# Contraction over 128 rows for the spread and bias products, and gate logits with the tokens stationary

## The chip, the cores and the metric

The kernel runs on one core of one Trainium2 chip. The metric is the device time of one execution in microseconds (us), lower is better. The core has five engines that run side by side and wait for one another by semaphores: TensorE (PE, matrix products; its weight loads are listed apart as PEld), VectorE (DVE), ScalarE (ACT), GpSimd (POOL) and SyncE (SP, which issues DMAs here).

## What is computed

The reference has two residual blocks over x of shape (16, 128, 256), that is 16 batches of 128 tokens with 256 channels. The first is a gated long convolution; the second is a mixture of 8 experts, of which each token takes two:

```
x = x + xattn(ctx, ctx, layernorm(x), ssm_kernel, D, 8)      # causal convolution along 256, 16 heads of 8
t = layernorm(x).reshape(2048, 256)
logits = t @ w_gate                                          # 8 experts
top-2 of softmax(logits); combine = one_hot * softmax of the two weights
for e in range(8):
    h = gelu(t @ W1[e] + b1[e])                              # 128 hidden units
    out = out + combine[:, e:e+1] * (h @ W2[e] + b2[e])
x = x + out
```

## The kernel before

The 16 batches go in G = 4 groups of GB = 4 (512 tokens a group). The convolution is a product with a Toeplitz matrix per head: `convolve(g, s)` multiplies step s of group g (2 heads) on TensorE in plain f32, VectorE multiplies by the normed input and folds (`attend`, `fold`), GpSimd forms the pairs before (`pairs`) and finishes the folds (`folds`). The result is transposed back on TensorE (`attention_T`) and added to x (`residual`). Then come the second norm (VectorE statistics, GpSimd power, ScalarE scaling), transposes (`normed_T`), and the split of the normed tokens into a high and a low fp32r part, `xh` (ScalarE) and `xl` (VectorE, `lows`).

A product in full precision is three fp32r products, high by high, high by low, low by high (`product`, lines 271 to 276). They serve the up projection (`up`: 6 products of 512 columns for an expert) and the down projection (`outputs`: for each of 4 token tiles 3 products of 256 columns for an expert, all 8 experts accumulated in one PSUM tile, and at last the bias).

Three places of the expert block matter here.

**Spread.** `spread(n, e)` (L331) writes the combine weight of expert e for 512 tokens onto all 128 partitions: a selection matrix `pickr` is stationary, `cT` moves, and the contraction goes over 16 rows, `cT[0:2 * E, :]`. VectorE then multiplies it into the gelu output (`weigh`, L762).

**Bias.** At the end of a token tile, `matmul(o, cT[:, tok], b2r[:])` (L353) adds the combined bias. The contraction goes over `CR = P // 2` = 64 rows. `cT` is copied by ScalarE from the transposed combine weights (`combine`, L537).

**Logits.** `logits_T` (lines 381 to 387) makes the logits transposed, 8 experts by 512 tokens, with the gate weight of 8 columns stationary: 6 products. ScalarE copies them to `lT` (L519). `logits` (lines 389 to 395) transposes them with a plain f32 product against an 8 by 8 identity, a contraction over 8 rows; the trace has 8 instructions for the 4 tiles. VectorE's `router_max` (L703) reads the logits from PSUM and begins the router, a chain of some 20 small instructions with two powers on GpSimd.

The order of work is written out by hand for each engine in a function `iteration(t, prev, tail, nxt)`: group t's convolution tail, norm, router and first experts, the remaining experts of group t - 1, and the start of the convolution of group t + 1. On TensorE the order around the logits is: `outputs` of tile 0, `logits_T(t)`, `convolve(t+1, 3)`, `logits(t)`, `outputs` of tiles 1 to 3, `convolve(t+1, 4)`, `up` of experts 0 to 2, `combine_T`, `up` of expert 3, `spread` of experts 0 and 1, `convolve(t+1, 5)`; then, in the next call, `spread` and `up` alternate with `convolve` 6 and 7, with `spread` 6 and 7 after `attention_T`. On VectorE it is: `lows`, `attend` 2 and 3, `finish` of tile 0, router, `finish` of tiles 1 to 3, `attend` 4, `weigh` 0, `attend` 5, `weigh` 1. Groups 1 and 2 run in a hardware loop (`Fori(1, G - 1)`); the other calls and `last_group`, which does the last group's remaining experts, are written out. Each engine executes its list in order, so an instruction that waits holds back all that follows on its engine.

Of the kernel before, what the change touches and what calls it, by code (L numbers as in the profile page):

```python
# [18 lines left out]
B, HD, L = 16, 128, 256  # L19
H, DH = 16, 8  # L20
E, I = 8, 128
P = 128
GB = 4
G = B // GB
NC = L // P
CB = NC * GB
TOK = GB * P
# [5 lines left out]
HALF = H // 2  # L33
RING = 4
ZW = 72
CR = P // 2
EPS = 1e-5
EULER = 2.718281828459045

# [1 line left out]
def block_kernel(nc, x, k_src, toep_src, d_src, wgate, w1, b1t, w2, b2, out):  # L41
    F32 = mybir.dt.float32
    F32R = mybir.dt.float32r
    ALU = mybir.AluOpType
    ACT = mybir.ActivationFunctionType
    AX = mybir.AxisListType.X

    ctx = ExitStack()
    with ctx:
        def sb(name, shape, dt=F32):  # L50
            return ctx.enter_context(nc.sbuf_tensor(name, shape, dt))
# [4 lines left out]
        def sem(name):  # L56
            return ctx.enter_context(nc.semaphore(name))
# [5 lines left out]
        w2h = sb("w2h", [P, E, L], F32R)  # L63
        w2l = sb("w2l", [P, E, L], F32R)
        wg_sb = sb("wg_sb", [P, NC, E])
        wgh = sb("wgh", [P, NC, E], F32R)
        wgl = sb("wgl", [P, NC, E], F32R)
        b1_sb = sb("b1_sb", [P, E])
        b2_sb = sb("b2_sb", [CR, L])
        b2r = sb("b2r", [CR, L], F32R)  # L70
        d_sb = sb("d_sb", [P, H])
        ident = sb("ident", [P, P])
        ones = sb("ones", [P, P])
        rank_sb = sb("rank_sb", [P, GB, E])
        half = sb("half", [P, GB])
        euler = sb("euler", [P, GB])
        pick = sb("pick", [2 * E, E, P])
        pickr = sb("pickr", [2 * E, E, P], F32R)

        x_sb = sb("x_sb", [P, B, L])  # L80
        xn = sb("xn", [P, GB, L])
# [14 lines left out]
        xn2 = sb("xn2", [P, GB, L])  # L96
        xh = sb("xh", [P, NC, TOK], F32R)
        xl = sb("xl", [P, NC, TOK], F32R)
        lT = sb("lT", [E, TOK])
        lmax = sb("lmax", [P, GB])  # L100
        lsub = sb("lsub", [P, GB, E])
        lexp = sb("lexp", [P, GB, E])
# [17 lines left out]
        comb = sb("comb", [P, GB, E])  # L120
        combh = sb("combh", [P, GB, E], F32R)
        comb2 = sb("comb2", [P, GB, 4, P // 4])
        cT = sb("cT", [CR, TOK], F32R)

        hg = sb("hg", [P, RING, TOK])
        hw = sb("hw", [P, RING, TOK])
# [53 lines left out]
        x2T_ps = sem("x2T_ps")  # L180
        xh_ok = sem("xh_ok")
        xl_ok = sem("xl_ok")
        lT_ps = sem("lT_ps")
        lT_ok = sem("lT_ok")
        logit_ps = sem("logit_ps")
        route = sem("route")
        lexp_ok = sem("lexp_ok")
# [14 lines left out]
        MOMENTS = 5  # L202
        PARTS = 4
        LOW_POOL = 4
        ROUTE_MAX, ROUTE_SECOND, ROUTE_PAIR = 2, 8, 14
        ROUTE = 24

        def after(eng, s, value):

            if not isinstance(value, int) or value > 0:  # L210
                eng.wait_ge(s, value)
# [58 lines left out]
        def _(pe):  # L270
            def product(o, parts, start, stop):

                (ah, al), (bh, bl) = parts
                nc.tensor.matmul(o, ah, bh, start=start, stop=False)  # L274
                nc.tensor.matmul(o, ah, bl, start=False, stop=False)  # L275
                return nc.tensor.matmul(o, al, bh, start=False, stop=stop)  # L276

            def inputs_T(n):

                after(pe, lT_ok, n - 1)  # L280
                after(pe, cT_ok, n - 1)
                for b in range(GB):
                    pe.wait_ge(xn_ok, n * GB + b + 1)
                    for c in range(NC):
                        t = nc.tensor.transpose(tr_ps[c][:, b * P:(b + 1) * P],  # L285
                                                xn[:, b, c * P:(c + 1) * P], ident[:])
                        if b == GB - 1:
                            t.then_inc(xnT_ps, 1)
# [34 lines left out]
            def spread(n, e):  # L323

                if e == 0:
                    pe.wait_ge(cT_ok, n + 1)
                if e >= 2:
                    pe.wait_ge(hw_ok, n * E + e - 1)
                else:
                    after(pe, out_ok, n * GB + e - 1)  # L330
                nc.tensor.matmul(ob_ps[e % 2][:], pickr[:, e, :], cT[0:2 * E, :],  # L331
                                 start=True, stop=True).then_inc(cb_ok, 1)

            def outputs(n, t, experts, last=False):
# [43 lines left out]
                        if b == GB - 1:  # L378
                            t.then_inc(x2T_ps, 1)

            def logits_T(g):

                pe.wait_ge(xl_ok, (g + 1) * NC)
                for c in range(NC):
                    m = product(tr_ps[0][0:E, :], ((wgh[:, c, :], wgl[:, c, :]), (xh[:, c, :], xl[:, c, :])),
                                c == 0, c == NC - 1)
                m.then_inc(lT_ps, 1)

            def logits(g):

                pe.wait_ge(lT_ok, g + 1)
                for t in range(GB):
                    m = nc.tensor.matmul(tr_ps[1][:, t * E:(t + 1) * E], lT[:, t * P:(t + 1) * P], ident[0:E, 0:E],
                                         start=True, stop=True)
                m.then_inc(logit_ps, 1)

            def iteration(t, prev, tail, nxt):
# [35 lines left out]
                if tail:  # L433
                    if not prev:
                        pe.wait_ge(high_ok, PARTS)
                        pe.wait_ge(low_ok, 1)
                    logits_T(t)
                if nxt:
                    convolve(t + 1, 3, not tail)
                if prev and not nxt:  # L440
                    outputs(n, 1, range(LOW_POOL, E))
                if tail:
                    logits(t)
                if prev:
                    for tile in range(1 if nxt else 2, GB):
                        outputs(n, tile, range(LOW_POOL, E))
# [40 lines left out]
        def _(act):  # L487
# [22 lines left out]
            def normed(g):  # L510

                after(act, x2T_ps, g * NC)
                norm(g, xn2, rs2, sh2, shift2, xn2_ok)
                after(act, m1_ok, g * E)
                for c in range(NC):
                    act.wait_ge(x2T_ps, g * NC + c + 1)
                    nc.scalar.copy(xh[:, c, :], tr_ps[c][:]).then_inc(xh_ok, 1)
                act.wait_ge(lT_ps, g + 1)
                nc.scalar.copy(lT[:], tr_ps[0][0:E, :]).then_inc(lT_ok, 1)  # L519

            def gelu(n, e):

# [11 lines left out]
            def combine(n):  # L534

                act.wait_ge(cT_ps, n + 1)
                nc.scalar.copy(cT[:], tr_ps[1][0:CR, :]).then_inc(cT_ok, 1)  # L537

            def router(n):

# [37 lines left out]
            inputs(0, 1)  # L578
            norm1(1)
            act.wait_ge(w_in, WEIGHTS)  # L580
            for dst, src in ((wgh, wg_sb[:]), (w1h, w1_raw), (w2h, w2_raw), (b2r, b2_sb[:])):
                nc.scalar.copy(dst[:], src).then_inc(high_ok, 1)
            iteration(0, False, True, True)
            with nc.scalar.Fori(1, G - 1) as t:
                iteration(t, True, True, True)
# [9 lines left out]
        def _(dve):  # L595
# [99 lines left out]
            def wide(ap):  # L695
                return bass.AP(tensor=ap.tensor, offset=ap.offset, ap=[*ap.ap[:2], [0, E]])

            def router_max(n):

                step = stepper(n, 0)  # L700
                lg = tr_ps[1][:, 0:GB * E].rearrange("p (t e) -> p t e", t=GB)
                dve.wait_ge(logit_ps, n + 1)
                step(nc.vector.reduce_max(lmax[:], lg, AX))  # L703
                done = step(nc.vector.tensor_tensor(lsub[:], lg, wide(lmax[:]), ALU.subtract), wait=False)
                assert done == ROUTE_MAX

            def router_top(n):
# [63 lines left out]
            def weight_low(part, full, high, highs):  # L771

                dve.wait_ge(high_ok, highs)
                nc.vector.tensor_tensor(part, full, high.bitcast(F32), ALU.subtract).then_inc(low_ok, 1)
# [21 lines left out]
            def iteration(t, prev, tail, nxt):  # L796
# [30 lines left out]
                if prev:  # L827
                    for e in range(LOW_POOL, E):
                        low(n, e)
                elif tail:  # L830
                    weight_low(wgl[:], wg_sb[:], wgh[:], 1)
                    weight_low(w2l[:], w2_raw, w2h[:], 3)
                if tail:
                    lows(t)
                if tail and not prev:
                    weight_low(b2r[CR // 2:], b2_sb[CR // 2:], b2r[CR // 2:], 4)
                if nxt:
                    attend(t + 1, 2)
                    attend(t + 1, 3)
# [212 lines left out]
```

## Time and profile before

| quantity | value |
|---|---|
| median of 3 runs | 239.29 us (238.87 to 240.34) |
| span of the profiled execution, first to last instruction | 237.1 us |
| PE busy | 204.3 us, 86% of the span |
| PEld busy | 154.6 us, 65% |
| DVE busy | 187.9 us, 79% |
| POOL busy | 129.5 us, 55% |
| ACT busy | 87.1 us, 37% |
| mean granted TensorE clock | 0.978 |

The profile shows one execution. No time is given for that execution beyond its span, so the span is the time that a trace argument can be made against; the median of the runs lies 2.2 us above it. Busy is the share of time in which an engine has an instruction under way; the end of a matrix product is modelled, and products overlap, so the distance from one start to the next says more than a product's own duration. The chain of work is followed back from the last instruction: at each step to what released it, or to the instruction before it on its engine.

### The profile page before, as it was taken

To read this page: it belongs to the slowest core of one execution; us is meant where nothing else is said; L and a number is where in the kernel's file an instruction comes from. 1 tells how busy PE (TensorE), PEld (TensorE's weight loads), DVE (VectorE), ACT (ScalarE), POOL (GpSimd) and SP (SyncE) were. 2 spreads that over 40 slices of the span, in tenths; PEclk is the share of its full clock that TensorE was granted. 3 is DMA by queue.
4 is the path that set the end of the run, shared out by engine and by line. 5 is a ranking of instruction groups with operands and counts; after the bars stand their busy time and mean duration, and the time that the engine had idled before them with its cause. 6 is when DMAs were issued, how large, how long until landed. Compare 5 with 4: busy or idle time off the path is not lost.

```text
span 237.1 us, 3509 instructions
## 1 busy us (share of the span) xinstructions
PE 204.3 (86%) x1048; PEld 154.6 (65%) x1048; DVE 187.9 (79%) x466; ACT 87.1 (37%) x160; POOL 129.5 (55%) x153
## 2 busy tenths in 40 slices
PE   0197666494989999989999999899999999999995
PEld 0074445262856568959766679688776797866784
DVE  5889998999888998998949989998479873723711
ACT  2270603130244374622243574141444363355500
POOL 6884887697545787625435994546345620307000
PEclk9999999959799999999999999999999999999999
DMA  6999120020002000000140000001000000100011
GB/s 226 373 347 292 38 66 0 3 68 0 0 0 66 6 0 0 3 0 24 66 133 0 0 0 0 0 1 65 25 0 0 0 4 22 44 22 3 0 44 44
DMA packets 9900, 11.77 MB, mean 50 GB/s; under 512 B 1120, under 2 KB 8352, under 8 KB 9888
## 3 DMA queue, kind: packets, MB, share of 16 engines
q1 hardware_dynamic: 9360, 11.10, 14.4%
q10 hardware_dynamic: 528, 0.52, 0.7%
q8 instruction: 6, 0.10, 0.2%
q14 instruction: 6, 0.05, 0.1%
HBM read 9.52 MB, written 2.10 MB: 49 GB/s over the span
## 4 chain that ended last, share of the span: by engine, by line
PE 43%; DVE 36%; issue 9%; POOL 6%; ACT 3%; DMA 2%; DVEq 1%; ACTq 0%; POOLq 0%
DVE z L657 10%; PE m_ps L274 6%; DVE z L640 5%; PE m_ps L275 5%; PE m_ps L276 5%; PE y_ps L300 4%; DVE z L647 4%; DVE st L610 4%; PE ob_ps L331 3%; POOL z L921 2%; DVE xl L787 2%; PE y_ps L301 2%; PE tr_ps L274 2%; PE ob_ps L274 2%; PE tr_ps L367 2%
## 5 line engine op out<-in xcount | busy, mean ns | idle before, releaser
L300 PE MATMUL y_ps<-kv,toep 128*128 128x320 f32 x128 | 51.1, 483 | 8.9 <-DVE z L647 7.8
L657 DVE TENSOR_TENSOR z<-z 128x512 f32<-128x512 f32 x64 | 50.1, 788 | 0.1
L921 POOL TENSOR_TENSOR z<-z 128x128 f32<-128x128 f32 x32 | 19.8, 620 | 42.8 <-DVE z L657 42.8
L914 POOL TENSOR_TENSOR kv<-kx 128x640 f32<-128x640 f32 x32 | 41.8, 1309 | 0.0
L762 DVE TENSOR_TENSOR hw<-hg,ob_ps 128x512 f32<-128x512 f32 x32 | 21.2, 680 | 17.2 <-PE ob_ps L331 15.0
L526 ACT ACTIVATE hg<-m_ps,b_sb 128x512 f32<-128x512 f32 x32 | 21.9, 696 | 32.9 <-PE m_ps L276 32.9
L640 DVE TENSOR_TENSOR z<-y_ps,qx 128x320 f32<-128x320 f32 x64 | 30.8, 481 | 4.0 <-PE y_ps L301 3.2
L301 PEld LDWEIGHTS y_ps<-kv,toep 128*128 128x128 f32 x128 | 26.0, 203 | 11.6 <-issue 2.4
L300 PEld LDWEIGHTS y_ps<-kv,toep 128*128 128x128 f32 x128 | 21.8, 202 | 16.7 <-issue 7.6
L532 ACT CAST hh<-hw 128x512 fp32r<-128x512 f32 x32 | 19.6, 627 | 28.5 <-DVE hw L762 28.4
L301 PE MATMUL y_ps<-kv,toep 128*128 128x160 f32 x128 | 29.2, 311 | 0.0
L274 PE MATMUL m_ps<-xh,w1h 128*128 128x512 f32 x64 | 27.6, 432 | 0.0
L932 POOL TENSOR_TENSOR hl<-hw,hh 128x512 fp32r<-128x512 f32 x16 | 21.0, 1330 | 7.8 <-ACT hh L532 7.8
L276 PE MATMUL m_ps<-xh,w1l 128*128 128x512 f32 x64 | 25.3, 395 | 0.0
L275 PE MATMUL m_ps<-xl,w1h 128*128 128x512 f32 x64 | 25.2, 394 | 0.0
L503 ACT ACTIVATE xn<-x_sb,sh,rs 128x256 f32<-128x256 f32 (+1 forms) x32 | 16.6, 590 | 16.3 <-POOL sh L897 16.0
L647 DVE TENSOR_TENSOR z<-y_ps,qx 128x192 f32<-128x192 f32 x64 | 22.0, 343 | 0.0
L927 POOL TENSOR_TENSOR o_sb<-z 128x128 f32<-128x128 f32 x32 | 19.0, 592 | 2.7 <-POOL z L921 0.3
L895 POOL TENSOR_TENSOR rs<-mo,half 128x4 f32<-128x4 f32 x8 | 8.8, 1103 | 13.5 <-DVE mo L618 13.5
L274 PE MATMUL m_ps<-w2h,hh 128*128 128x256 f32 x48 | 14.6, 304 | 1.5 <-DVE hl L768 1.5
L274 PEld LDWEIGHTS m_ps<-xh,w1h 128*128 128x128 f32 x64 | 12.0, 188 | 5.8 <-issue 3.5
L285 PE MATMUL tr_ps<-ident,xn 128*128 128x128 f32 x32 | 5.2, 314 | 11.1 <-ACT xn L503 11.1
(124 smaller groups left out, 409.1 us busy)
## 6 DMA issues: line engine op xcount, KB each, us to landing
kx<-k SPq DMA_DIRECT2D x8, 384.0 KB, 3.1
toep<-ssm SPq DMA_DIRECT2D x4, 512.0 KB, 8.5
out<-x_sb SPq DMA_DIRECT2D x16, 128.0 KB, 1.7
x_sb<-x SPq DMA_DIRECT2D x1, 1024.0 KB, 12.7
hw<-w SPq DMA_DIRECT2D x2, 512.0 KB, 11.5
hg<-w SPq DMA_DIRECT2D x1, 1024.0 KB, 5.2
x_sb<-x ACTq DMA_DIRECT2D x1, 512.0 KB, 4.0
x_sb<-x SPq DMA_DIRECT2D x1, 512.0 KB, 7.3
```

The source lines that it names most:

```text
L274: nc.tensor.matmul(o, ah, bh, start=start, stop=False)
L275: nc.tensor.matmul(o, ah, bl, start=False, stop=False)
L276: return nc.tensor.matmul(o, al, bh, start=False, stop=stop)
L300: nc.tensor.matmul(yp[:, 0:2 * n], toep[:, h, 0:P], k, start=True, stop=False)
L301: nc.tensor.matmul(yp[:, n:2 * n], toep[:, h, P:2 * P], k[:, 0:n], start=False, stop=True).then_inc(y_ok, 1)
L526: nc.scalar.activation(hg[:, e % RING, :], m1_ps[e % 2][:], ACT.Gelu, bias=b1_sb[:, e:e + 1], scale=1.0).then_inc(gelu_ok, 1)
L640: nc.vector.tensor_tensor(rows[:, :, 0:NPAIR].rearrange("p c (d i) -> p c d i", d=ND), yv, q_far, ALU.mult)
L647: nc.vector.tensor_tensor(mirror, yv[:, :, 1:ND - 1, :], q_near, ALU.mult).then_inc(z_ok, 1)
L657: nc.vector.tensor_tensor(zz[:, :, 0:n], zz[:, :, 0:n], zz[:, :, n:2 * n], ALU.add).then_inc((fold1, fold2)[k], 1)
L762: nc.vector.tensor_tensor(hw[:, e % RING, :], hg[:, e % RING, :], ob_ps[e % 2][:], ALU.mult).then_inc(hw_ok, 1)
L914: nc.gpsimd.tensor_tensor(dst, near, far, ALU.mult).then_inc(kv_ok, 1)
L921: nc.gpsimd.tensor_tensor(zz[:, :, 0:8], zz[:, :, 0:8], zz[:, :, 8:16], ALU.add).then_inc(fold3, 1)
```

## The change

`CR` becomes 128, so `cT`, `b2_sb` and `b2r` have 128 rows (the host repeats the bias 16 times instead of 8), `pick` and `pickr` have 128 rows of which rows 16 to 127 are zero, and both the spread and the bias products contract over 128 rows. Rows of `cT` that hold no weight are zero.

The two gate weight tiles become one, `wgr`, with the high and the low half side by side. The transposed logits, their copy and the transposes back are gone. Instead each token tile is stationary: for a tile two products of `xh` with 16 moving columns (both halves of the gate weight) and two of `xl` with 8 (the high half), 16 products for a group, issued where `logits_T` stood. VectorE adds the two halves with one more reduction (`reduce_sum` into `lg_sb`) ahead of the router's maximum, and the router's semaphore counts move by one. TensorE no longer waits for the copy in `inputs_T`.

```diff
-CR = P // 2
+CR = P
+QR = P // 4
...
-        wgh = sb("wgh", [P, NC, E], F32R)
-        wgl = sb("wgl", [P, NC, E], F32R)
+        wgr = sb("wgr", [P, NC, 2, E], F32R)
...
-        pick = sb("pick", [2 * E, E, P])
-        pickr = sb("pickr", [2 * E, E, P], F32R)
+        pick = sb("pick", [P, E, P])
+        pickr = sb("pickr", [P, E, P], F32R)
...
-        cT = sb("cT", [CR, TOK], F32R)
+        cT = sb("cT", [P, TOK], F32R)
...
             def inputs_T(n):
-                after(pe, lT_ok, n - 1)
                 after(pe, cT_ok, n - 1)
...
-                nc.tensor.matmul(ob_ps[e % 2][:], pickr[:, e, :], cT[0:2 * E, :],
+                nc.tensor.matmul(ob_ps[e % 2][:], pickr[:, e, :], cT[:],
                                  start=True, stop=True).then_inc(cb_ok, 1)
...
-            def logits_T(g):
+            def logits(g):
                 pe.wait_ge(xl_ok, (g + 1) * NC)
-                for c in range(NC):
-                    m = product(tr_ps[0][0:E, :], ((wgh[:, c, :], wgl[:, c, :]), (xh[:, c, :], xl[:, c, :])),
-                                c == 0, c == NC - 1)
-                m.then_inc(lT_ps, 1)
-            def logits(g):
-                pe.wait_ge(lT_ok, g + 1)
                 for t in range(GB):
-                    m = nc.tensor.matmul(tr_ps[1][:, t * E:(t + 1) * E], lT[:, t * P:(t + 1) * P], ident[0:E, 0:E],
-                                         start=True, stop=True)
+                    tok = slice(t * P, (t + 1) * P)
+                    o = t * 2 * E
+                    for c in range(NC):
+                        nc.tensor.matmul(tr_ps[1][:, o:o + 2 * E], xh[:, c, tok],
+                                         wgr[:, c].rearrange("p r e -> p (r e)"), start=c == 0, stop=False)
+                    for c in range(NC):
+                        m = nc.tensor.matmul(tr_ps[1][:, o:o + E], xl[:, c, tok], wgr[:, c, 0],
+                                             start=False, stop=c == NC - 1)
                 m.then_inc(logit_ps, 1)
...
-                    logits_T(t)
+                    logits(t)
...
-                if tail:
-                    logits(t)
...
-                act.wait_ge(lT_ps, g + 1)
-                nc.scalar.copy(lT[:], tr_ps[0][0:E, :]).then_inc(lT_ok, 1)
...
-                nc.scalar.copy(cT[:], tr_ps[1][0:CR, :]).then_inc(cT_ok, 1)
+                nc.scalar.copy(cT[:], tr_ps[1][:]).then_inc(cT_ok, 1)
...
-                lg = tr_ps[1][:, 0:GB * E].rearrange("p (t e) -> p t e", t=GB)
+                lg = tr_ps[1][:, 0:GB * 2 * E].rearrange("p (t r e) -> p t e r", t=GB, r=2)
                 dve.wait_ge(logit_ps, n + 1)
-                step(nc.vector.reduce_max(lmax[:], lg, AX))
-                done = step(nc.vector.tensor_tensor(lsub[:], lg, wide(lmax[:]), ALU.subtract), wait=False)
+                step(nc.vector.reduce_sum(lg_sb[:], lg, AX))
+                step(nc.vector.reduce_max(lmax[:], lg_sb[:], AX))
+                done = step(nc.vector.tensor_tensor(lsub[:], lg_sb[:], wide(lmax[:]), ALU.subtract), wait=False)
```

## Rows read from the trace of the kernel before

**Rows 1.** Page, chain that ended last: shares of the span by engine.

```profile
PE 43%; DVE 36%; issue 9%; POOL 6%; ACT 3%; DMA 2%; DVEq 1%; ACTq 0%; POOLq 0%
```

**Rows 2.** Chain in order of time, second loop turn: start us, us, what.

```profile
103.44 0.40 PE tr_ps L274
...
122.94 0.06 DVE z L640
...
153.44 0.40 PE tr_ps L274
```

**Rows 3.** Timeline around a spread: start us, us, engine, line, operation.

```profile
133.28 0.19 PEld L276 LDWEIGHTS m_ps<-xh,w1l 128*128 128x128 f32 x1
133.51 0.39 PE L276 MATMUL m_ps<-xh,w1l 128*128 128x512 f32 x1
133.82 0.18 PEld L331 LDWEIGHTS ob_ps<-cT,pickr 16*128 16x128 f32 x1 [0.36 <-issue]
133.83 0.49 PE L331 MATMUL ob_ps<-cT,pickr 16*128 16x512 f32 x1
...
134.59 0.39 PE L275 MATMUL m_ps<-xl,w1h 128*128 128x512 f32 x1
...
134.81 0.39 PE L276 MATMUL m_ps<-xh,w1l 128*128 128x512 f32 x1
```

**Rows 4.** Timeline of PE around a bias product.

```profile
110.87 0.28 PE L276 MATMUL ob_ps<-w2h,hl 128*128 128x256 f32 x1
111.08 0.38 PE L353 MATMUL ob_ps<-b2r,cT 64*128 64x256 f32 x1
...
111.61 0.28 PE L275 MATMUL ob_ps<-w2l,hh 128*128 128x256 f32 x1
111.73 0.29 PE L276 MATMUL ob_ps<-w2h,hl 128*128 128x256 f32 x1
```

**Rows 5.** Timeline of PE around the logits of group 1.

```profile
100.01 0.43 PE L301 MATMUL y_ps<-kv,toep 128*128 128x160 f32 x2
...
100.41 0.28 PE L275 MATMUL m_ps<-w2l,hh 128*128 128x256 f32 x1
...
103.44 0.40 PE L274 MATMUL tr_ps<-xh,wgh 128*8 128x512 f32 x1 [0.27 <-DVE xl L787]
...
104.83 0.70 PE L300 MATMUL y_ps<-kv,toep 128*128 128x320 f32 x2
...
106.18 0.43 PE L301 MATMUL y_ps<-kv,toep 128*128 128x160 f32 x2
106.54 1.05 PE L393 MATMUL tr_ps<-ident,lT 8*128 8x8 f32 x8
...
107.75 0.28 PE L275 MATMUL m_ps<-w2l,hh 128*128 128x256 f32 x1
```

**Rows 6.** Timeline of DVE from the logits to the first weigh.

```profile
105.84 0.49 DVE L640 TENSOR_TENSOR z<-y_ps,qx 128x320 f32<-128x320 f32 x1 [0.20 <-PE y_ps L301]
...
116.11 0.22 DVE L749 TENSOR_TENSOR comb<-comb,combh 128x64 f32<-128x64 f32 x1
...
121.76 0.69 DVE L762 TENSOR_TENSOR hw<-hg,ob_ps 128x512 f32<-128x512 f32 x1 [2.84 <-PE ob_ps L331]
```

**Rows 7.** Timeline of DVE around the start of the next group's convolution.

```profile
137.91 0.49 DVE L640 TENSOR_TENSOR z<-y_ps,qx 128x320 f32<-128x320 f32 x1 [0.28 <-POOL o_sb L927]
...
139.45 1.28 DVE L677 TENSOR_TENSOR x_sb<-x_sb,tr_ps 128x512 f32 x2
```

**Rows 8.** Timeline of PE in the last group: last spread, first product of expert 7.

```profile
222.92 0.50 PE L331 MATMUL ob_ps<-cT,pickr 16*128 16x512 f32 x1
...
225.63 0.39 PE L274 MATMUL y_ps<-w2h,hh 128*128 128x256 f32 x1 [0.16 <-DVE hl L768]
```

**Rows 9.** Page, granted clock in 40 slices; timeline of PE in group 0.

```profile
PEclk9999999959799999999999999999999999999999
...
58.30 0.81 PE L300 MATMUL y_ps<-kv,toep 128*128 128x320 f32 x2 [3.13 <-DVE z L647]
```

More of the change, by code:

```diff
@@ L65, in block_kernel @@
         wg_sb = sb("wg_sb", [P, NC, E])
-        wgh = sb("wgh", [P, NC, E], F32R)
-        wgl = sb("wgl", [P, NC, E], F32R)
+        wgr = sb("wgr", [P, NC, 2, E], F32R)
         b1_sb = sb("b1_sb", [P, E])
-        b2_sb = sb("b2_sb", [CR, L])
-        b2r = sb("b2r", [CR, L], F32R)
+        b2_sb = sb("b2_sb", [P, L])
+        b2r = sb("b2r", [P, L], F32R)
         d_sb = sb("d_sb", [P, H])
@@ L98, in block_kernel @@
         xl = sb("xl", [P, NC, TOK], F32R)
-        lT = sb("lT", [E, TOK])
+        lg_sb = sb("lg_sb", [P, GB, E])
         lmax = sb("lmax", [P, GB])
@@ L182, in block_kernel @@
         xl_ok = sem("xl_ok")
-        lT_ps = sem("lT_ps")
-        lT_ok = sem("lT_ok")
         logit_ps = sem("logit_ps")
@@ L204, in block_kernel @@
         LOW_POOL = 4
-        ROUTE_MAX, ROUTE_SECOND, ROUTE_PAIR = 2, 8, 14
-        ROUTE = 24
+        ROUTE_MAX, ROUTE_SECOND, ROUTE_PAIR = 3, 9, 15
+        ROUTE = 25
         def after(eng, s, value):
@@ L580, in _ @@
             act.wait_ge(w_in, WEIGHTS)
-            for dst, src in ((wgh, wg_sb[:]), (w1h, w1_raw), (w2h, w2_raw), (b2r, b2_sb[:])):
-                nc.scalar.copy(dst[:], src).then_inc(high_ok, 1)
+            for dst, src in ((wgr[:, :, 0], wg_sb[:]), (w1h[:], w1_raw), (w2h[:], w2_raw), (b2r[:], b2_sb[:])):
+                nc.scalar.copy(dst, src).then_inc(high_ok, 1)
             iteration(0, False, True, True)
@@ L830, in iteration @@
                 elif tail:
-                    weight_low(wgl[:], wg_sb[:], wgh[:], 1)
+                    weight_low(wgr[:, :, 1], wg_sb[:], wgr[:, :, 0], 1)
                     weight_low(w2l[:], w2_raw, w2h[:], 3)
@@ L835, in iteration @@
                 if tail and not prev:
-                    weight_low(b2r[CR // 2:], b2_sb[CR // 2:], b2r[CR // 2:], 4)
+                    weight_low(b2r[QR:2 * QR], b2_sb[QR:2 * QR], b2r[QR:2 * QR], 4)
                 if nxt:
```

## The prediction

> **What bounds the kernel now.** I read the chain of waits first, by engine [rows 1]: TensorE and VectorE share it, 43% and 36%, so a gain on either counts only in the stretches where that engine holds the chain. The chain in order of time then splits the kernel [rows 2]. A loop turn lasts 50.0 us (153.44 less 103.44). From the logits at 103.44 to 122.94 every piece of the chain is TensorE's, back to back: call this stretch A. From 122.94 to 153.44 it is almost all VectorE's. Group 0 is VectorE's up to its first spread, and the last group, from its logits to the end, is TensorE's again. So the question is what the change takes from TensorE in A (twice) and in the last group (once).
>
> The timeline of TensorE shows what there is to take. Products of 512 columns start every 0.23 us (134.59, 134.81), and the weight load of each starts with the product before it (load at 133.28 for the product at 133.51), so it is hidden. The spread's load over 16 rows waits until 133.82, and its product starts with it; the 128-row product behind it pays the same [rows 3]. From 133.51 to 134.59 three steps take 1.08 us where three at 0.23 take 0.69: **0.39 us for one excursion to fewer rows, about 0.2 for going in and 0.2 for coming out**. The bias over 64 rows shows the same: 110.87 to 111.61 is 0.74 where three steps of 0.12 take 0.36, so 0.38 [rows 4]. Of the other possible causes, a small stationary matrix is no reason: the 128-row products with 8 stationary columns run 1.39 us for six, 0.23 each [rows 5]. What the slow ones share is the number of contraction rows.
>
> **The change, part by part.** *Spread, bias.* Both become 128-row products of the same columns, so the product's own 0.23 or 0.12 stays and the excursion goes. Adjacent ones share one: spreads 0 and 1, and 6 and 7; in the last group 0 and 1, 2 and 3. What a new 128-row product pays is bounded by nothing (hidden load) and 0.39 (no gain); I take nothing, since every 128-row product after another in rows 3 and 4 has its load hidden.
>
> *Logits.* Before, six products take 1.39 us (103.44 to 104.83), and the transposes 1.17: from 106.18 to 107.75 is 1.57, where the same step from a convolution to a down product without them takes 0.40 (100.01 to 100.41). Together 2.56 [rows 5]. After, 16 products with a 128-column load each and 16 or 8 moving columns. No row has that shape in fp32r. The nearest are the eight with 8 moving columns and a 128-column load, 1.05 us in all or 0.13 each with the end of the last [rows 5], and the 256-column ones at 0.12 [rows 4]. I take 0.12, 1.92 in all, a gain of 0.64. The far end is a load that each product pays in the open, 0.12 + 0.2, 5.1 in all; below 0.11 or so the 8-column row excludes.
>
> *ScalarE* loses the copy to `lT`; it waited for TensorE there, nothing. Its copies and VectorE's casts of the wider tiles keep their elements per partition: nothing, hidden in the opening. *DMA:* the bias is 64 KB more in the opening, needed only at the first tile's bias: nothing. *VectorE* gets a reduction of 64 elements, 0.22 us by the nearest instruction of that size [rows 6], four times, on the router's chain.
>
> *What moves.* `convolve(t+1, 3)` now stands behind all logit products: later by 1.92 - 1.39 = 0.53. VectorE already waits for it (0.20 at 105.84), so all of that passes on, and with the reduction VectorE runs 0.75 later to the end of `attend` 4. It was idle for 2.84 before the first `weigh` at 121.76, so free at 118.92, now at 119.67 [rows 6].
>
> *Stretch A.* TensorE gains 0.64 on the logits, 3 x 0.39 on the biases of tiles 1 to 3 (tile 0's lies before 103.44, hidden behind `lows`), 0.39 on spreads 0 and 1: **2.20**. Does VectorE allow it? The first spread's result comes 0.64 + 1.17 + 0.2 earlier, at 119.75: VectorE is ready 0.1 before. `combine_T` waits for the router: before, it stands 2.4 us ahead of `weigh` 0 (four transposes, six products of 0.23, a spread), at 119.3, now 117.5; the router's last instruction ends at 116.33, now 117.1 [rows 6]. Both hold, narrowly. A counts twice: 4.40.
>
> *The VectorE stretch.* Spread 4 starts when VectorE releases it, so only leaving it gains (0.2); spread 5 gains 0.39. The next group's transposes come 0.59 earlier. VectorE waited only 0.28 for what follows from them, and goes from there to the residual in 1.54 almost without a gap [rows 7]. I take 0.3, between nothing and 0.59, twice: 0.6. Biases, spreads 2, 3, 6 and 7 are covered by VectorE's work there and count nothing; without that cover each would be 0.39.
>
> *Group 0 and the turn of group 3.* In group 0 the spread pair gives 0.39 and the reduction takes 0.22: 0.17. In the last turn spread 2 leads to a convolution that VectorE waits for: 0.39.
>
> *Last group.* As A, 2.20, less 0.2, as the first bias and the 8-row products are neighbours there and share a change; spreads 2 with 3, 4, 5, 6: 4 x 0.39 = 1.56; spread 7 only going in, 0.2, because from it to expert 7's first product (222.92 to 225.63) the chain runs over VectorE and ScalarE [rows 8]; four biases, the last without coming out: 3.5 x 0.39 = 1.37. Sum 5.13.
>
> **Sum:** 4.40 + 0.6 + 0.17 + 0.39 + 5.13 = 10.7 us. The span of 237.1 becomes 226.4. The median of the runs stands 2.2 above the span, and I carry that over: 239.29 - 10.7 = **228.6 us**.
>
> **The rivals.**
> 1. *VectorE becomes the bound in A.* For it: margins of 0.1 and 0.4 against a delay of 0.75, and its small router instructions stretch when GpSimd works beside them. Against: 2.84 of idle time that has to be used up first. If half of each A's gain goes (2.2), the 0.6 too, and the last group's chain from spread to product (2.7 us an expert [rows 8]) holds back 1 us, the gain is 6.9: 232.4 us.
> 2. *The new logit products pay their loads in the open.* 5.1 for 1.92, three groups: 9.5 lost, 238.1 us; half of that, 233.4. For: 16 columns stream far too briefly to hide a load. Against: the 8-column row at 0.13.
> 3. *The change doesn't do what it says; rows are not the cause.* Then spreads and biases stay as they are, and only the logits gain: 2 x 0.64 + 0.6 - 0.22 = 1.7, 237.6 us. Against it rows 3 and 4 agree at 16 and 64 rows, and loads at 128 rows start under the product before [rows 3]. The Trainium skill (TensorE: Matmul & The Clock Gate, Part 3: Packing small matmuls) says that a weight load overlaps products in flight only when their row groups differ; by that rule 128 rows behind 128 would stay in the open, and this rival's 237.6 would hold. The trace disagrees with it, by the load at 133.28 under the product of the same rows [rows 3].
> 4. *Slower: the clock.* In group 0 the granted clock is at half (1.2 GHz, digits 5 and 7) around a stretch where TensorE waited 3.13 us [rows 9]. TensorE will now reach its waits for VectorE's `lows` about 1 us sooner, and the logits stream few columns; if the clock falls to 1.2 GHz as A begins and stays so for 10 us in each of three groups, at half speed that costs 3 x 5 = 15, net +4.3: 243.6 us. It is slower than before from 7.1 us at half clock a group. Against: in the loop the digits are all 9, with waits there too.
>
> **Chances.** Forecast 0.63; rival 1 0.22; rival 2 0.05; rival 3 0.05; rival 4 0.05. The forecast's own range is 225.8 (VectorE's stretch at 0.59 a turn, coming out of spread 7 gained, products at 0.11, and 1 us of waits I did not count) to 230.5 (A at three quarters, 0.8 lost in the last group). The range of 8 in 10 reaches over rival 1: 225.8 to 233.8. About 1% is what a measurement of this kernel tells from no change. Faster by over 1%: forecast, rival 1 and half of rival 2, 0.88; within 1%: rival 3 and the rest of 2, 0.07; slower 0.05.
>
> **What would show it.** Each step right: the step from `up` product to spread 0.23 and the bias 0.12, with loads that start under the product before; sixteen logit products in about 1.9 us; VectorE's wait before `weigh` 0 down from 2.84 to some tenths; a loop turn of 47.5 us; from the last logits to the end 5 us less. Wrong: a gap before a 128-row spread (rival 3); 0.3 from one logit product to the next (2); TensorE idle before `combine_T` or the first spread (1); a digit under 9 in the clock's row inside the loop (4).

## The result and the profile after

The changed kernel takes **232.66 us** (median of 4 runs, 232.3 to 233.07), the kernel before beside it 239.81 (4 runs): a ratio of 0.9715, 95% interval 0.9666 to 0.9764. The forecast was 228.6, the range 225.8 to 233.8. So the sign and the range held, and the forecast lies 4 us below the result. The profiled run took 232.3 with a span of 230.55; before it was 238.87 with 237.14. The predicted span was 226.4.

The page of the changed kernel, the chain that ended last and the granted clock in 40 slices (they answer to [rows 1] and [rows 9]):

```profile
DVE 44%; PE 37%; issue 9%; POOL 4%; ACT 2%; DMA 2%; DVEq 1%; ACTq 0%
...
PEclk9999999957599999995999999998999999999999
```

TensorE's share of the chain fell from 43% to 37%, as a change to TensorE's work should make it. But the clock's row has a 5 in its 19th slice, from 104 us on, and an 8 in the 28th, from 156 us on: inside the loop, where every digit was 9 before. That is the sign that the prediction named for rival 4.

The timeline around a spread and, behind it, around a bias (start us, us, engine, line, operation):

```profile
132.89 0.39 PE L274 MATMUL m_ps<-xh,w1l 128*128 128x512 f32 x1
132.89 0.19 PEld L328 LDWEIGHTS ob_ps<-cT,pickr 128*128 128x128 f32 x1
...
133.11 0.39 PE L328 MATMUL ob_ps<-cT,pickr 128*128 128x512 f32 x1
...
133.34 0.39 PE L272 MATMUL m_ps<-xh,w1h 128*128 128x512 f32 x1
```

```profile
111.62 0.28 PE L274 MATMUL ob_ps<-w2h,hl 128*128 128x256 f32 x1
111.74 0.28 PE L350 MATMUL ob_ps<-b2r,cT 128*128 128x256 f32 x1
111.86 0.28 PE L272 MATMUL ob_ps<-w2h,hh 128*128 128x256 f32 x1
```

Against [rows 3] and [rows 4]: the spread's load starts with the product before it, the steps around the spread are 0.23 and those around the bias 0.12. The excursion of 0.39 is gone, as predicted.

TensorE's timeline around the logits of group 1 (answers to [rows 5]):

```profile
100.82 0.38 PE L272 MATMUL m_ps<-w2h,hh 128*128 128x256 f32 x1 [1.04 <-DVE hl L760]
...
102.02 0.39 PE L385 MATMUL tr_ps<-wgr,xh 128*128 128x16 f32 x2 [0.46 <-DVE xl L779]
102.26 0.36 PE L388 MATMUL tr_ps<-wgr,xl 128*128 128x8 f32 x2
102.49 0.37 PE L385 MATMUL tr_ps<-wgr,xh 128*128 128x16 f32 x2
...
103.16 0.47 PE L388 MATMUL tr_ps<-wgr,xl 128*128 128x8 f32 x2
103.48 0.58 PE L385 MATMUL tr_ps<-wgr,xh 128*128 128x16 f32 x2
103.91 0.57 PE L388 MATMUL tr_ps<-wgr,xl 128*128 128x8 f32 x2
104.34 0.88 PE L297 MATMUL y_ps<-kv,toep 128*128 128x320 f32 x1
...
152.45 0.39 PE L385 MATMUL tr_ps<-wgr,xh 128*128 128x16 f32 x2 [0.46 <-DVE xl L779]
...
154.26 1.21 PE L297 MATMUL y_ps<-kv,toep 128*128 128x320 f32 x2
```

Two products take 0.23 at first, so one takes about 0.115 (0.12 was assumed). From 103.48 on, two take 0.43: the same products at about half the rate. In the next turn all sixteen keep the first rate, 1.81 us (152.45 to 154.26; 1.92 was assumed), and the convolution behind them is slow. The windows of the two loop turns show why (window, its length, then busy time and instructions in brackets for PE, PEld, DVE, ACT and POOL, then the granted clock, DMA share, GB/s):

```profile
100.00:104.00 4.00, 2.72 (x19) 2.52 (x19) 4.00 (x9) 0.00 (x0) 0.22 (x1) 0.91 0.00 0
104.00:108.00 4.00, 4.00 (x13) 3.21 (x13) 1.65 (x5) 0.00 (x0) 2.12 (x3) 0.50 0.00 0
108.00:112.00 4.00, 4.00 (x28) 4.00 (x28) 3.43 (x17) 1.51 (x2) 0.55 (x1) 0.74 0.10 34
150.00:154.00 4.00, 2.50 (x20) 2.09 (x19) 4.00 (x8) 0.00 (x0) 0.65 (x1) 1.00 0.00 0
154.00:158.00 4.00, 4.00 (x16) 3.22 (x16) 2.45 (x7) 0.00 (x0) 2.12 (x3) 0.57 0.00 0
```

0.50 is 1.2 GHz. The clock fell during the logits of group 1, just behind them in the next turn, and came back in the third window: 0.91, 0.50 and 0.74 make 0.7, 4.0 and 2.1 us at half, 6.8 in all. In the next turn 0.57 makes 3.4 us. In the kernel before, the same stretches are at 1.00.

VectorE's timeline shows who waited for it (answers to [rows 6]):

```profile
106.32 0.49 DVE L631 TENSOR_TENSOR z<-y_ps,qx 128x320 f32<-128x320 f32 x1 [2.10 <-PE y_ps L298]
...
121.54 0.69 DVE L754 TENSOR_TENSOR hw<-hg,ob_ps 128x512 f32<-128x512 f32 x1 [1.88 <-PE ob_ps L328]
...
170.39 0.69 DVE L754 TENSOR_TENSOR hw<-hg,ob_ps 128x512 f32<-128x512 f32 x1 [1.23 <-PE ob_ps L328]
```

The wait for the convolution behind the logits was 0.20 and is 2.10. The wait before the first `weigh`, which was to fall from 2.84 to some tenths, is still 1.88 and 1.23: TensorE still sets the end of stretch A.

The chain in order of time gives the loop turn (answers to [rows 2]):

```profile
102.02 0.39 PE tr_ps L385 x2
...
152.45 0.39 PE tr_ps L385 x2
```

The turn lasts 50.43 us where 47.5 was predicted and 50.0 stood before. The last group does what was forecast for it.

By stretch, in the two profiled runs. A is counted here from the end of the last `xl` to the first `weigh`; the sums close on the two spans:

| stretch | before | after | change | predicted |
|---|---|---|---|---|
| start to the first `xl`'s end | 51.50 | 50.73 | -0.77 | 0 |
| group 0: A | 20.02 | 20.06 | +0.04 | -0.17 |
| A, groups 1 and 2 | 18.38, 18.40 | 19.58, 17.99 | +1.20, -0.41 | -2.20 each |
| VectorE's stretch, twice | 31.87, 31.62 | 31.18, 30.85 | -0.69, -0.77 | -0.3 each |
| the same in the last turn | 24.76 | 24.55 | -0.21 | -0.39 |
| last `xl` to the end | 40.60 | 35.61 | -4.99 | -5.13 |
| span | 237.14 | 230.55 | -6.59 | -10.7 |

The one row that is far off is A: +1.20 and -0.41 make +0.79 against -4.40, so 5.2 are missing there. The other rows together come out 1.1 better than predicted. The first row is not the change's: in the eleven kernels below it lies between 50.55 and 52.09.

### The profile page after: what moved, and what is told of

The parts are those of the page before. It is cut to its first block, busy times and chain, and to the rows that moved or that the text cites. A ratio compares the mean times of both kernels' runs of the same rounds, so it can differ in the third digit from the quotient of the medians.

```text
span 230.6 us, 3525 instructions
## 1 busy us (share of the span) xinstructions
PE 193.5 (84%) x1056; PEld 159.4 (69%) x1056; DVE 187.9 (81%) x470; ACT 85.0 (37%) x156; POOL 129.2 (56%) x153
## 4 chain that ended last, share of the span: by engine, by line
DVE 44%; PE 37%; issue 9%; POOL 4%; ACT 2%; DMA 2%; DVEq 1%; ACTq 0%
DVE z L648 10%; DVE z L631 6%; PE m_ps L272 5%; PE m_ps L273 5%; DVE st L601 5%; PE m_ps L274 5%; PE y_ps L297 5%; DVE z L638 5%; DVE hl L760 3%; DVE hw L754 3%; PE y_ps L298 2%; DVE xl L779 2%; DVE x_sb L668 2%; PE ob_ps L328 2%; DMA x_sb<-x 2%
## 5 line engine op out<-in xcount | busy, mean ns | idle before, releaser
L297 PE MATMUL y_ps<-kv,toep 128*128 128x320 f32 x128 | 52.8, 497 | 9.8 <-DVE z L638 8.9
L298 PEld LDWEIGHTS y_ps<-kv,toep 128*128 128x128 f32 x128 | 27.2, 213 | 12.5 <-issue 3.9
L297 PEld LDWEIGHTS y_ps<-kv,toep 128*128 128x128 f32 x128 | 22.9, 210 | 15.8 <-DVE z L638 9.1
L298 PE MATMUL y_ps<-kv,toep 128*128 128x160 f32 x128 | 30.7, 325 | 0.0
L272 PE MATMUL m_ps<-xh,w1h 128*128 128x512 f32 x64 | 26.0, 407 | 0.0
L272 PE MATMUL m_ps<-w2h,hh 128*128 128x256 f32 x48 | 15.7, 327 | 2.1 <-DVE hl L760 2.1
L930 POOL TENSOR_TENSOR exp<-euler,second 128x4 f32<-128x4 f32 x4 | 4.1, 1019 | 19.7 <-DVE lrec L718 19.7
```

The lines of the kernel that those rows point to most:

```text
L297: nc.tensor.matmul(yp[:, 0:2 * n], toep[:, h, 0:P], k, start=True, stop=False)
L298: nc.tensor.matmul(yp[:, n:2 * n], toep[:, h, P:2 * P], k[:, 0:n], start=False, stop=True).then_inc(y_ok, 1)
```

## The experiments

The theory after the result: the rows part does what was predicted, and the logits part lets TensorE's clock fall in the loop, which costs more than the products save. The rivals: VectorE is the bound in A (rival 1 of the prediction), or the new logits products are dear by themselves (rival 2).

**1. The rows alone.** The kernel before with 128 rows in spread and bias, the logits as they were:

```diff
-CR = P // 2
+CR = P
...
-        pickr = sb("pickr", [2 * E, E, P], F32R)
+        pickr = sb("pickr", [P, E, P], F32R)
...
-                nc.tensor.matmul(ob_ps[e % 2][:], pickr[:, e, :], cT[0:2 * E, :],
+                nc.tensor.matmul(ob_ps[e % 2][:], pickr[:, e, :], cT[:],
```

> The kernel before with spread and bias over 128 rows; logits as before. Theory: each excursion to fewer rows costs 0.39 us and is gone, worth two loop turns of 3 x 0.39 + 0.39 = 1.56 each, 0.6 in the VectorE stretch, 0.8 in group 0 and the turn of group 3, 4.4 in the last group: 8.9 us in all, about 231 us, if the clock stays at 2.4 GHz in the loop. If the wait of TensorE ahead of the logits is enough by itself to bring the clock down, up to 4.8 of it is lost: 235.5. Rival (rows are not the cause): 239.8, no change, and a gap of 0.3 us before each 128-row spread.

Measured: 229.87 us, ratio 0.9602 (0.9529 to 0.9674), span 227.70. It is faster than the whole change. The clock's row of its page has digits under 9 only in group 0:

```profile
PEclk9999999779679999999999999999999999999999
```

A is 17.04 in both turns. By the prediction's own terms without the logits the gain is 9.0 us; measured are 9.4, with an interval of 7.8 to 11.3. TensorE waits ahead of the logits as long as in the changed kernel, 1.04 and 0.47 us where that has 1.04 and 0.46, and the clock stays up:

```profile
100.69 0.39 PE L275 MATMUL m_ps<-w2h,hh 128*128 128x256 f32 x1 [1.04 <-DVE hl L769]
...
101.89 0.39 PE L275 MATMUL tr_ps<-xh,wgh 128*8 128x512 f32 x1 [0.47 <-DVE xl L788]
```

So these waits alone don't bring it down in A; what differs there is the logits products.

**2. The logits alone.** The changed kernel with 64 and 16 rows back in bias and spread:

```diff
-CR = P
+CR = P // 2
...
-                nc.tensor.matmul(ob_ps[e % 2][:], pickr[:, e, :], cT[:],
+                nc.tensor.matmul(ob_ps[e % 2][:], pickr[:, e, :], cT[0:2 * E, :],
```

> The changed kernel with spread over 16 and bias over 64 rows again; new logits. Theory: 16 logit products at 0.112 us each gain 0.77 on each of three stretches where TensorE is the bound, the reduction costs 0.22 in group 0: 237.7 us if the clock stays up. If the 16-column products by themselves bring the clock to 1.2 GHz in the loop, 3 to 5 us are lost and it is slower than the kernel before: 240.5 to 242.5. Rival (VectorE is the bound after the logits): no gain, 239.8, with the clock at 2.4 GHz.

Measured: 242.28 us, ratio 1.0117 (1.0083 to 1.015): 1.2% slower than before. Windows just behind the logits, columns as above:

```profile
105.00:109.00 4.00, 4.00 (x19) 3.22 (x18) 2.54 (x7) 0.00 (x0) 2.12 (x3) 0.64 0.00 0
156.00:160.00 4.00, 4.00 (x19) 3.32 (x19) 2.75 (x7) 0.00 (x0) 2.12 (x3) 0.66 0.00 0
```

So the two parts add: -9.4 and about +3. With the rows in, the logits part costs 2.8 (229.87 to 232.66; the slowest run of the rows alone, 231.29, is faster than the fastest of the whole change, 232.3), without them 3.0 (239.27 to 242.28).

**3. The waits ahead of the logits filled.** The changed kernel with 14 products of 256 columns put into TensorE's waits for `hl` and `xl`; they add into columns that nothing reads:

```diff
+            def fill(times):
+                for _ in range(times):
+                    nc.tensor.matmul(down_ps[0][:, L:2 * L], w2h[:, 0, 0:P], w2h[:, 1, :], start=False, stop=False)
...
-                    outputs(n, 0, range(LOW_POOL, E))
+                    outputs(n, 0, range(LOW_POOL, E - 1))
+                    fill(9)
+                    outputs(n, 0, range(E - 1, E), pad=5)
```

> The changed kernel with 14 extra 256-column products in each turn, issued in TensorE's waits for VectorE around expert 7 of the first token tile, into columns that nobody reads. Theory: the clock falls to 1.2 GHz because TensorE has little to do there; kept busy it stays at 2.4 GHz through the loop, conv 3 and the tile behind it run at full speed, and 3.2 us of the first loop turn and 1.6 of the second come back: 228 us. Rival (the missing gain went to VectorE as the new bound): 232.7 or a little more, although the clock is up.

Measured: 231.22 us, 0.9618 (0.9546 to 0.969), between the rows alone and the changed kernel, and short of the 228 of the theory. (In the last turn, which had no fall, the filler only adds work: the last stretch is 36.62 instead of 35.61.) Its two loop turns differ, and so make a comparison inside one run. Windows behind the logits in turn 1 and turn 2:

```profile
104.00:108.00 4.00, 4.00 (x19) 3.25 (x20) 2.65 (x7) 0.00 (x0) 2.12 (x3) 0.68 0.00 0
...
152.00:156.00 4.00, 4.00 (x30) 3.62 (x30) 3.30 (x10) 0.00 (x0) 1.43 (x3) 1.00 0.00 0
```

TensorE starts 19 products in four us in one and 30 in the other. A is 17.99 with the fall and **16.43 without it**. This prices the clock in A of the changed kernel. The first turn without a fall has 16.64 to 16.66 (runs 4 to 6), so 19.58 less 16.65 and 17.99 less 16.43 are 2.93 and 1.56, together 4.5 us. And it shows the next bound: the first `weigh` of turn 2 follows without a wait.

```profile
168.59 0.68 DVE L762 TENSOR_TENSOR hw<-hg,ob_ps 128x512 f32<-128x512 f32 x1
```

**4. Wider logits products.** The changed kernel with the gate weight repeated, so that a logits product moves 128 or 120 columns instead of 16 or 8; loads, count and order are the same, and the repeats are not read:

```diff
-        wgr = sb("wgr", [P, NC, 2, E], F32R)
+        wgr = sb("wgr", [P, NC, WR, E], F32R)
...
-                        nc.tensor.matmul(tr_ps[1][:, o:o + 2 * E], xh[:, c, tok],
+                        nc.tensor.matmul(tr_ps[1][:, o:o + P], xh[:, c, tok],
```

> The changed kernel with the gate weight repeated so that every logit product moves 128 or 120 columns instead of 16 or 8; loads, count and order of the products are the same, and the router reads the same 16 columns of each tile. Theory: a product's step is set by its weight load, so the 16 products still take 0.11 us each; and the clock fell because the narrow products stream almost nothing after a wait, so with wide ones it stays at 2.4 GHz in the loop: the stretch from the logits to the first weigh is 16.4 us in both turns, 228 us. Rival (the wait ahead is enough, whatever the products are): the clock falls as before, 232.7.

Measured: 230.7 us, 0.962 (0.9555 to 0.9684). The sixteen products still take 1.83 us in the first turn. Again one turn with a fall and one without, this time the other way round:

```profile
104.00:108.00 4.00, 4.00 (x31) 3.68 (x31) 3.30 (x8) 0.00 (x0) 2.12 (x3) 1.00 0.00 0
...
152.00:156.00 4.00, 4.00 (x20) 3.33 (x20) 2.46 (x8) 0.00 (x0) 2.09 (x3) 0.68 0.00 0
```

Products that move eight times the columns and more cost the kernel less than narrow ones: the price of the logits part is not in their own streaming. A is 16.66 and 18.06.

**5. Both, wide products and filled waits** (the filler in the loop turns alone).

> The changed kernel with wide logit products and with the filler in the loop turns, both as before. Theory: the wait and the narrow products together bring the clock down; with both gone it stays at 2.4 GHz through the loop in the profile and the mean clock is 0.970, with both loop stretches from the logits to the first weigh at 16.5 us: 229.5 us. Rival (the clock falls for another reason, for instance by time alone): falls in the loop as often as with wide products alone, mean clock 0.963 to 0.970, 230.7.

Measured: 230.76 us, 0.962 (0.9556 to 0.9685). The clock stays up in both turns:

```profile
104.00:108.00 4.00, 4.00 (x30) 3.61 (x30) 3.30 (x10) 0.00 (x0) 1.54 (x3) 1.00 0.00 0
...
152.00:156.00 4.00, 4.00 (x31) 3.62 (x30) 3.30 (x10) 0.00 (x0) 1.42 (x3) 1.00 0.00 0
```

So narrow products with the waits filled, or wide ones behind the waits, still let the clock fall in one turn of two (runs 3 and 4); with both changed it fell in none. That is one profile of each. The mean clock is on record for every run and agrees: 0.947 to 0.948 in all four runs of the changed kernel, 0.956 to 0.976 in run 3, 0.963 to 0.970 in run 4, 0.970 to 0.978 here. No run of these three kernels is as slow as the fastest of the changed kernel (232.3). But the time is no better than with one of the two. A is 16.65 and 16.42, 0.4 to 0.6 under that of the rows alone, and the turns are 48.12 and 41.55 against 47.89 and 41.58. What A gains is given back in VectorE's stretch behind it, 31.47 instead of 30.85 and 25.12 instead of 24.55. So against the changed kernel's 50.43 and 42.54 the two turns gain 3.3 us in all, not 4.5. Run 9 looks for the reason.

**6. Outputs of two tiles in turn.** In the changed kernel TensorE waits for each `hl` of experts 4 to 7 in tile 0 and meets tile 1 without waits later. Here the two tiles take turns, so real work fills the waits:

```diff
-                    outputs(n, 0, range(LOW_POOL, E))
+                    for e in range(LOW_POOL, E):
+                        for tile in range(2):
+                            outputs(n, tile, range(e, e + 1))
...
-                    for tile in range(1 if nxt else 2, GB):
+                    for tile in range(2, GB):
```

> The changed kernel with the second token tile's last four experts issued together with the first tile's, expert by expert, so that TensorE's waits for VectorE are filled with 1.5 us of work that stood behind the logits. Theory: as with the filler the clock stays up (4.8 back), and 1.5 us of work leaves the stretch that TensorE bounds; of it 0.5 a loop turn is to be had before VectorE becomes the bound, and 1.5 in the turn of group 3: 225.5 us. Rival (VectorE is the bound already): 232 us.

Measured: 228.76 us, 0.9545 (0.9476 to 0.9615), where the changed kernel has 0.9715. There is no fall in the loop in the profiled run; two of the other three runs have a mean clock of 0.954 and 0.955 and take 1.3 us more, so a fall in those is not excluded. A is 16.64 and 16.41, as in run 5, though 1.5 us of TensorE's work has left it: this is why the 225.5 of the theory was missed. VectorE's waits in turn 1, for the convolution behind the logits and before `weigh` 0:

```profile
104.75 0.49 DVE L631 TENSOR_TENSOR z<-y_ps,qx 128x320 f32<-128x320 f32 x1 [0.70 <-PE y_ps L298]
...
118.44 0.67 DVE L754 TENSOR_TENSOR hw<-hg,ob_ps 128x512 f32<-128x512 f32 x1
```

The first was 0.20 before: VectorE is late by 0.5 because `convolve(t+1, 3)` stands behind all sixteen products, as the prediction worked out (0.53). The second is gone: VectorE is the bound in A.

**7. The rows alone with tiles in turn,** in two forms: in every turn (with tile 2 moved as well in the last one), and in the loop turns only.

> Rows alone (spread and bias over 128 rows, logits as in the kernel before), with the second token tile's last four experts issued together with the first tile's. Theory: the stretch from the logits to the first weigh, 17.0 us with rows alone, gives up to 1.5 of TensorE's work away but stops where VectorE becomes the bound, at about 16.4; the last group gives 1.3: 227.4 us, ahead of both rows alone (229.9) and the changed kernel with two tiles (228.8). Rival (the old logits' copy and transposes hold the router back once TensorE has less to do): 228.8 to 229.9.

> Rows alone with the second tile's experts beside the first's in the loop turns only; the turn of group 3, where TensorE did not wait for VectorE there and the second tile only held up the logits, as in rows alone. Theory: a loop turn is 46.9 us as with two tiles everywhere (rows alone 47.9), the last stretch 36.4 as with rows alone: 227.8 us. Rival (the loop turns' gain comes back as a wait in the turn of group 3): 229, as with two tiles everywhere.

Measured: 229.08 us, 0.9552 (0.9471 to 0.9633), and 228.9, 0.9549 (0.9495 to 0.9604). Neither time can be told from that of the rows alone (0.9602), and both theories named a shorter one; what follows is read from the profiles. Both have a first loop turn of 46.91 and A at 15.5, and lose some of that in the last turn or in group 0. VectorE in the second form, from the last `xl` (its end is at 103.91) to the first `weigh`, which has no wait:

```profile
102.64 1.27 DVE L793 TENSOR_TENSOR xl<-tr_ps,xh 128x512 fp32r<-128x512 f32 x2
...
119.41 0.69 DVE L768 TENSOR_TENSOR hw<-hg,ob_ps 128x512 f32<-128x512 f32 x1
```

A is 0.9 us shorter than the shortest with the new logits (16.41). The old logits let VectorE through sooner; the new ones do not.

**8. How many rows cost something.** The changed kernel with the spread over 64 rows for even experts and 96 for odd ones:

```diff
-                nc.tensor.matmul(ob_ps[e % 2][:], pickr[:, e, :], cT[:],
+                rows = (64, 96)[e % 2]
+                nc.tensor.matmul(ob_ps[e % 2][:], pickr[0:rows, e, :], cT[0:rows, :],
```

> The changed kernel with the spread of even experts over 64 rows and of odd ones over 96. Theory: any number of rows below 128 costs the same excursion, 0.39 us, so the step from an up product to a lone spread and on to the second product behind it is 1.08 us again for both, and the time is about 3.5 us above the changed kernel's: 236. Rival (the cost goes with the share of the array that is left out): 96 rows cost clearly less than 64, or nothing.

Measured: 235.72 us, one run. Timeline of both kinds of spread:

```profile
131.25 0.49 PE L329 MATMUL ob_ps<-cT,pickr 64*128 64x512 f32 x1 [0.40 <-DVE hw L755]
131.67 0.19 PEld L272 LDWEIGHTS m_ps<-xh,w1h 128*128 128x128 f32 x1 [0.24 <-issue]
131.67 0.50 PE L272 MATMUL m_ps<-xh,w1h 128*128 128x512 f32 x1
...
132.94 0.39 PE L274 MATMUL m_ps<-xh,w1l 128*128 128x512 f32 x1
132.94 0.19 PEld L329 LDWEIGHTS ob_ps<-cT,pickr 96*128 96x128 f32 x1
133.17 0.40 PE L329 MATMUL ob_ps<-cT,pickr 96*128 96x512 f32 x1
...
133.41 0.39 PE L272 MATMUL m_ps<-xh,w1h 128*128 128x512 f32 x1
```

After 64 rows the next load starts with its product, 0.42 behind the spread. Around 96 rows every step is 0.23 or 0.24 and the load is hidden. My expectation, that any number below 128 costs the same, was wrong. The time, 3.1 us above the changed kernel's, says little here: its loop has falls of the clock in both turns (A is 18.19 and 19.84). The Trainium skill (TensorEngine Tiling (Array Packing), Tiling Modes) lists row-tiled modes for 64 and for 32 rows and untiled ones for 128, and says that a change of the mode drains TensorE. The runs agree as far as 64 and 16 rows pay for the change, 0.39 us for there and back; 96 rows, which the page does not list, behave like 128.

**9. What gives A's gain back.** Run 7's second form with GpSimd's pair product of step 7 moved:

```diff
                     folds(t + 1, 3)
-                    pairs(t + 1, 7)
                     folds(t + 1, 4)
+                    pairs(t + 1, 7)
```

and the changed kernel with both moves.

> The rows part alone with the outputs of tiles 0 and 1 taken in turn in the loop (as in the run with a loop turn of 46.91 us), and on GpSimd the pair product of step 7 (pairs, 1.25 us) moved behind the folds of step 4, so that it no longer lies beside VectorE's 512-wide fold of step 5. In the run without this move that fold takes 1.25 us where it lies beside the pair product (120.50 to 121.75 on GpSimd) and 0.68 elsewhere, and the stretch from the first weigh to the next lows is 31.41 us where the rows alone, whose wait lets the pair product pass first, have 30.85. Theory (the fold is slowed by GpSimd's product beside it): the fold back at 0.68, the stretch at 30.85, loop turn 46.35, group-3 turn 40.0, time 227.8 us. Rival (the stretch is longer for another reason): 31.41 and 228.9 us as without the move. Nothing of the computation is left out.

> The changed kernel (both parts) with the same two moves: the outputs of tiles 0 and 1 taken in turn in the loop, and the pair product of step 7 behind the folds of step 4. Theory (the logits part costs time only through the clock and through VectorE's wait for the convolution behind all logits): no fall of the clock in the loop, A at 16.4 us, the following stretch at 30.85 instead of 31.42, turns of 47.3, last stretch 35.6: 0.7 us less than the rows alone there, 1.0 us more in each of the two loop turns, so about 1 us slower than the other kernel of this call: 228.8 us. Rival (with the clock up the logits part pays as predicted, 0.64 a group): 1 us faster than the other, 226.8 us.

The fold in run 7's second form, the first without this move:

```profile
120.50 1.25 POOL L920 TENSOR_TENSOR kv<-kx 128x640 f32<-128x640 f32 x1
...
121.05 1.25 DVE L663 TENSOR_TENSOR z<-z 128x512 f32<-128x512 f32 x1
```

and with it:

```profile
121.67 0.68 DVE L663 TENSOR_TENSOR z<-z 128x512 f32<-128x512 f32 x1
...
124.38 1.25 POOL L920 TENSOR_TENSOR kv<-kx 128x640 f32<-128x640 f32 x1
```

Shown: VectorE's fold takes 0.57 more beside GpSimd's product, and the stretch goes from 31.41 to 31.04, of the 30.85 expected. The kernels above agree. In the loop turns whose VectorE still waits about 1 us or more before the first `weigh`, the product is through before the fold begins, and the fold takes 0.68; in those with no such wait (runs 3 to 7) the two meet, and it takes 1.12 to 1.33. So the shorter A is, the surer the two meet. Run 5 has it in both turns:

```profile
122.26 1.33 DVE L659 TENSOR_TENSOR z<-z 128x512 f32<-128x512 f32 x1
```

The Trainium skill (SBUF — State Buffer, SBUF: two separate sides) says that a VectorE instruction with two SBUF inputs and a GpSimd instruction that reads SBUF shut each other out of one pair of ports, and the later one waits. The fold ends 0.55 after the product and takes 0.68 alone, which fits that nearly.

The times: 228.4 us, 0.9539 (0.9494 to 0.9584), for the rows alone, which can't be told from the 0.9549 without the move. The first loop turn gained 0.39, and the turn behind it lost 0.37, with the clock at half for part of 180 to 186 us in this run and not in the run without the move. For the changed kernel: 230.22, 0.9597 (0.954 to 0.9654), with A at 16.63 and 16.42 and a first loop turn of 47.63 against 46.52. The differences of 1.1 and 0.9 us in the two turns are about what the theory gave; the rival, that with the clock up the new logits gain 0.64 a group, falls. The last stretch did not come out as expected, 37.14 instead of 35.6: the clock falls just behind the last group's logits (0.57 from 194 to 198 us). The medians are 1.8 apart, 1.2 without the slowest of this kernel's runs (229.56), and the two intervals overlap; so this too is read from the profiles.

## Why the prediction was right, and where it was not

**Rows** (right). 128 contraction rows remove the excursion. Worth 9.4 us alone (7.8 to 11.3), 9.0 by the prediction's terms. The last stretch came within 0.14 of its 5.13. VectorE's stretch was mis-sized: 0.3 taken, 0.69 and 0.77 measured; the rows alone have 0.83 and 0.77. That is more than the upper end of 0.59 that was kept for it.

**The logits' own cost** (right). 0.113 to 0.115 a product, loads hidden, in TensorE's time. With the clock up A fell to 16.43, 0.24 off the predicted 16.2; there VectorE no longer waits, so TensorE's own saving is at least that. Rivals 2 and 3 are out by the timelines.

**The step that failed** is in "Stretch A": that 2.20 saved there count twice. It rested on the clock at 2.4 GHz through the loop. Rival 4 named the mechanism, narrow columns and a TensorE that reaches its waits sooner, and it got 0.05, because "in the loop the digits are all 9, with waits there too". That was true of a kernel whose logits move 512 columns, and said nothing of one that moves 16. Its size was overdrawn too: 10 us in three groups were assumed; there were 6.8 and 3.4 in two. At half speed that is 5.1 us. Of the 5.2 missing in A, 4.5 are the clock's by run 3, and 0.7 are VectorE's, which is the bound at 16.65 and 16.43. But the clock is not the whole of the 4.1 by which the forecast's span is short: with the clock up VectorE's stretches take 1.2 back (run 5), so it is worth 3.3 there.

**The range** of 225.8 to 233.8 held in part by luck. Its upper end was drawn for rival 1, at 0.22, and the time came near it mostly by the mechanism of rival 4, at 0.05. The terms named for the lower end give 226.3 (0.58 + 0.2 + 0.48 + 1 below 228.6), not 225.8; nothing hangs on that.

**Rival 1** would have come next. With the clock up VectorE has no wait before `weigh` 0 (runs 3 to 6), as its 0.53 and 0.22 later start foretold; the margin of 0.1 was none. And the 0.4 to 0.6 that A still gains over the rows alone is given back beside GpSimd's product. So the logits part is worth nothing in the loop even at full clock; only the last group keeps its 0.7 (35.69 in run 5 against 36.40 for the rows alone).

**What stays open.** Why the clock falls in one turn and not in the other of the same run (runs 3 and 4), and how much narrow work it bears. Narrow products are not needed for a fall: all kernels, the one before too, fall in group 0, at places that differ, and three profiles (run 7's first form and both of run 9) have a fall near 180 us behind a wait of TensorE of 1.8 to 2.0 us, two of them with the old logits; others pass the same place without one. In A of the loop turns, the profiles with the old logits have no fall (ten turns, four of them with the waits unfilled), and those with narrow products behind unfilled waits have one in every turn (six turns: the changed kernel, runs 2 and 8). The runs show that filling the waits, or widening the products, makes a fall rarer; what exactly the chip counts they don't show.

## What to carry to other kernels

A product that replaces another is costed with its duration and with what it does to the clock: where narrow products stand next to waits of TensorE, put work that is ready into the waits first (here outputs of a second tile, 4 us), and look at the granted clock of that stretch. A small contraction among full ones costs its change of rows twice; filling it up to 128 rows was free, and so were 96. When a change has two parts, run them apart: one gave all of the gain here and the other took nearly a third of it back.

## What the runs showed of the hardware

- 96 rows among products of 128 cost nothing, 64 and 16 cost 0.38 to 0.39 us for there and back.
- The granted clock can fall in the middle of a busy kernel, during or just behind narrow products that follow a wait: to 1.2 GHz, here for about 3.4 and 6.8 us, with two logits products in 0.43 us instead of 0.23.
- VectorE's 512-wide fold takes 0.68 us alone and 1.12 to 1.33 where it meets GpSimd's 640-wide product.
